# Attention and feed-forward layer on eight cores: bias split moved to an earlier stage, a third x2 buffer and a later order of turns in the output projection

**Profiler page.** How to read it: one execution, slowest core, us unless ns; L and a number is a source line. 1 busy time by engine, 2 the same in 40 slices (tenths; PEclk the granted TensorE clock), 3 DMA queues, 4 the chain that set the end, 5 groups by cost and what they waited for, 6 DMA issues and landing times. The chain is left out here.

```text
span 2708.8 us, 36130 instructions; the slowest of 8 cores (2691.9 to 2708.8 us)
## 1 busy us (share of the span) xinstructions
PE 2441.6 (90%) x11664; PEld 1107.0 (41%) x11664; DVE 1154.7 (43%) x1498; ACT 815.9 (30%) x1380; POOL 534.8 (20%) x471
## 2 busy tenths in 40 slices
PE   4999899997999999999978887579999989999996
PEld 2344344442444444444424444234444434444443
DVE  1101200008888888888858776011121221121123
ACT  0001000003777777777754555000000200000002
POOL 1332243335222222222223545100000000000000
PEclk9999999997999999999989898789999999999998
DMA  8966787745355554555556775872222579322247
GB/s 265 268 155 164 216 242 218 212 130 123 109 152 162 159 157 147 159 157 149 165 172 237 250 260 205 283 252 86 78 70 76 157 266 308 118 70 78 70 155 264
DMA packets 176950, 471.64 MB, mean 174 GB/s; under 512 B 15618, under 2 KB 23938, under 8 KB 163586
## 3 DMA queue, kind: packets, MB, share of 16 engines
q1 hardware_dynamic: 170580, 424.77, 52.0%
q10 hardware_dynamic: 6192, 44.57, 4.3%
HBM read 359.70 MB, written 101.19 MB: 170 GB/s over the span
## 5 line engine op out<-in xcount | busy, mean ns | idle before, releaser
L29 PE MATMUL pf<-wbf,x2T 128*128 128x512 bf16 x4096 | 920.1, 382 | 57.0 <-DMA wbf<-wbb_d 44.6
L487 DVE TENSOR_REDUCE racc<-sS 128x1 f32<-128x1024 f32 x512 | 611.8, 1222 | 69.8 <-PE sS L29 59.8
L29 PEld LDWEIGHTS pf<-wbf,x2T 128*128 128x128 bf16 x4096 | 401.6, 98 | 554.8 <-issue 84.0
L531 ACT ACTIVATE probs<-rb 128x512 bf16<-128x512 f32 x1024 | 547.4, 598 | 166.7 <-PE rb L29 165.8
L966 DVE TENSOR_TENSOR r<-pf,r 128x512 bf16<-128x512 f32 x128 | 86.1, 672 | 757.9 <-PE pf L29 757.7
L29 PE MATMUL pp<-OT,w_bf 128*128 128x512 bf16 x1536 | 359.2, 387 | 46.3 <-DVE w_bf L199 39.5
L29 PE MATMUL rb<-qe,kTa 128*128 128x512 bf16 x1024 | 321.4, 380 | 46.5 <-ACT probs L531 45.1
L29 PE MATMUL sS<-kTa,qm 128*128 128x512 bf16 x1024 | 312.9, 388 | 21.5 <-DVE racc L487 13.9
L29 PE MATMUL a<-probs,V 128*128 128x512 bf16 x1024 | 289.9, 380 | 0.2 <-ACT probs L531 0.2
L139 POOL CAST OT<-xstg 128x2048 bf16<-128x2048 f32 x96 | 181.7, 1893 | 409.7 <-PE pp L29 243.9
L386 POOL CAST wb<-wf 128x512 bf16<-128x512 f32 x256 | 156.7, 613 | 513.3 <-DMA wf<-wbT 512.5
(11 more groups left out here) (67 smaller groups left out, 1136.5 us busy)
## 6 DMA issues: line engine op xcount, KB each, us to landing
xstg<-xrot SPq DMA_DIRECT2D x96, 1024.0 KB, 7.5
wbf<-wbb_d SPq DMA_DIRECT2D x160, 512.0 KB, 3.8
wf<-wbT SPq DMA_DIRECT2D x256, 256.0 KB, 3.3
wbb_d<-wb SPq DMA_DIRECT2D x128, 256.0 KB, 3.5
xt<-xrow SPq DMA_DIRECT2D x16, 2048.0 KB, 9.4
out<-ost ACTq DMA_DIRECT2D x32, 1024.0 KB, 11.3
x2r_d<-xr SPq DMA_DIRECT2D x16, 1024.0 KB, 11.8
x2T_d<-x2t SPq DMA_DIRECT2D x16, 1024.0 KB, 13.5
```

What stands on the lines that cost most here:

```text
L29: return pe.matmul(o, l, r, start=st, stop=sp, skip_group_check=True)
L487: dve.reduce_max(racc[:, (q % 2) * 8 + c:(q % 2) * 8 + c + 1], S[i % 2][:], AX.X, negate=True).then_inc(s_sr, 1)
L531: act.activation(probs[s % 7][:, k * WE:k * WE + WE], R[(s * WE2 + k) % NE][:], AF.Exp).then_inc(s_exp, 1)
```

**Starting point.**

| what | value |
|---|---|
| time, median of 3 runs | 2706.52 us (2705.67 to 2707.32) |
| profiled execution: its own time, its span | 2710.51 us, 2708.8 us |
| spans of the eight cores | 2691.9 to 2708.8 us |
| TensorE busy over the span | 2441.6 us, 90% |
| VectorE, ScalarE, GpSimd busy | 1154.7, 815.9, 534.8 us |
| window 1440 to 1660 us (in `stage_o`): TensorE, VectorE, ScalarE, GpSimd busy | 181.1, 166.2, 116.3, 111.2 of 220 us |
| the same window: granted TensorE clock, DMA rate | 0.93, 242 GB/s |
| start of the last `stage_o` store, start of the first feed-forward load | 1706.38, 1709.56 us |

**Computes.**

```
# x: (4, 4096, 4096); attention with 8 heads of 64, unscaled scores, softmax / sqrt(512)
a   = softmax_attention(x, Wqk, Wv)                 # (tokens, 512)
x2  = layernorm(x + a @ Wo.T + Wo_b)                # 4096 columns
logits  = x2 @ W_router.T                           # 8 experts
combine = top-2 of softmax(logits), renormalised
h    = (x2 @ A_stack) * combine                     # 8 experts x rank 16
out  = layernorm(x2 + x2 @ W_base.T + b_base + 2 * h @ B_stack)
```

**Change tried.** The bias is loaded as 32 x 128 values in the projections' stage, split there by VectorE, and written as bf16 to a DRAM buffer; `stage_o` reads the two finished rows back by one DMA, which the first piece waits for. The load of the V bias in the projections moves from the head of the queue to the ninth chunk. `stage_o` has three `xn` buffers in place of two. Its turns and rank matmuls come one odd piece later, in one running order over tiles; the gate's first part stands behind a tile's sixth addition one tile later, its second part behind the second addition, the copy of the rank rows behind the third addition one tile later; ScalarE's gate exponential stands between the copies.

```diff
@@ stage_qkv
+        bof = wstg[0][0:32, 0:128]
+        bo2 = [wstg[1][0:32, i * 64:i * 64 + 64].bitcast(BF16) for i in range(2)]
...
-                sp.dma_start(bvb[:], K["c_bvB"].ap()).then_inc(d_b, 16)
...
+                    if n == 8:
+                        sp.dma_start(bvb[:], K["c_bvB"].ap()).then_inc(d_b, 16)
+                        sp.dma_start(bof, K["c_bo"].ap()).then_inc(d_bo, 16)
+                    if n == 16:
+                        for i in range(2):
+                            sp.wait_ge(s_bo, 1 + 2 * i)
+                            sp.dma_start(K["bo_d"].ap()[i, :, :], bo2[i]).then_inc(d_bo, 16)
...
+                dve.wait_ge(d_bo, 16)
+                dve.tensor_copy(bo2[0], bof).then_inc(s_bo, 1)
+                dve.wait_ge(s_bo, 1)
+                dve.tensor_tensor(bof, bof, bo2[0], ALU.subtract).then_inc(s_bo, 1)
+                dve.wait_ge(s_bo, 2)
+                dve.tensor_copy(bo2[1], bof).then_inc(s_bo, 1)
@@ stage_o
-        xn = [sb("xn%d" % i, [128, D], BF16) for i in range(2)]
+        xn = [sb("xn%d" % i, [128, D], BF16) for i in range(3)]
...
-                sp.dma_start(bof, K["c_bo"].ap()).then_inc(d_c, 16)
                 load_x(0)
+                sp.wait_ge(s_z, 1)
+                sp.dma_start(bo2[0:2, :].rearrange("i (p n) -> i p n", n=128), K["bo_d"].ap()
+                             ).then_inc(d_bo, 16)
+                load_x(1)
...
-                load_x(1)
-                sp.wait_ge(s_bo, 24)
                 load_x(2)
...
-                    if t == 0:
-                        pe.wait_ge(s_bo, 3 * c + 3)
+                    if n == 0:
+                        pe.wait_ge(d_bo, 16)
...
-                for t in range(NT + 4):
-                    if t >= 4:
-                        turn_hs(t - 4)
+                for t in range(NT + 5):
+                    if t >= 5:
+                        turn_hs(t - 5)
                     for c in range(8):
                         if t < NT:
                             piece(t, c)
-                        if 2 <= t < NT + 2 and c % 2:
-                            turn(t - 2, c // 2)
-                            if c > 1:
-                                ranks(t - 2, c // 2 - 1)
-                    if 2 <= t < NT + 2:
-                        ranks(t - 2, 3)
+                        k = 4 * t + c // 2 - 9
+                        if c % 2 and 0 <= k < 4 * NT:
+                            turn(k // 4, k % 4)
+                        if c % 2 and 0 <= k - 1 < 4 * NT:
+                            ranks((k - 1) // 4, (k - 1) % 4)
...
                 dve.memset(bo2[:], 0.0).then_inc(s_z, 1)
-                dve.wait_ge(s_z, 1)
-                dve.wait_ge(d_c, 16)
-                for c in range(8):
-                    cols = slice(c * 512, c * 512 + 512)
-                    dve.tensor_copy(bohi[:, cols], bof[:, cols]).then_inc(s_bo, 1)
...
-                for t in range(NT + 4):
+                for t in range(NT + 5):
                     for c in range(8):
                         if t < NT:
                             add_x(t, c)
-                        if c == 3 and 3 <= t < NT + 3:
-                            gate_b(t - 3)
+                        if c == 1 and 4 <= t < NT + 4:
+                            gate_b(t - 4)
+                        if c == 2 and t >= 5:
+                            keep_hs(t - 5)
+                        if c == 5 and 3 <= t < NT + 3:
+                            gate_a(t - 3)
                     if t < NT:
                         mean_var(t)
-                    if 2 <= t < NT + 2:
-                        gate_a(t - 2)
-                    if t >= 4:
-                        keep_hs(t - 4)
...
-                    wait_pos(act, s_tr, 4 * (t - 1))
-                    wait_pos(act, s_xr, 4 * (t - 1))
+                    wait_pos(act, s_tr, 4 * (t - 2))
+                    wait_pos(act, s_xr, 4 * (t - 2))
...
-                for t in range(NT + 2):
-                    if t >= 2:
-                        copy_out(t - 2)
+                for t in range(NT + 3):
+                    for k in range(4 * t - 9, 4 * t - 5):
+                        if 0 <= k < 4 * NT:
+                            copy_out(k)
+                        if k == 4 * t - 7 and t >= 3:
+                            gate_exp(t - 3)
                     if t < NT:
                         normalise(t)
-                    if t >= 2:
-                        gate_exp(t - 2)
```

More of the change, by code:

```diff
@@ L97, in stage_qkv @@
     d_b = nc.alloc_semaphore("p_db")
+    d_bo = nc.alloc_semaphore("p_dbo")
+    s_bo = nc.alloc_semaphore("p_bo")
     with ExitStack() as st:
@@ L117, in load_wv @@
                 def load_wv(dc):
+                    if dc == 0:
+                        sp.wait_ge(s_bo, 3)
+                        sp.wait_ge(d_bo, 48)
                     wait_pos(sp, s_wc, 16 + dc - 1)
                     sp.dma_start(wstg[dc % 2][:], w_r[2][:, dc, :]).then_inc(d_wv.sem(dc), 16)
-                sp.dma_start(bvb[:], K["c_bvB"].ap()).then_inc(d_b, 16)
                 for n in range(NX):
@@ L545, in stage_o @@
     s_arc = nc.alloc_semaphore("o_arc")
-    s_bo = nc.alloc_semaphore("o_bo")
+    d_bo = nc.alloc_semaphore("o_dbo")
     s_z = nc.alloc_semaphore("o_z")
@@ L578, in stage_o @@
         hsT = sb("hsT", [128, T], BF16)
-        bof, bohi = xt[2][0:2, :], xr[1][0:2, :]
         st6 = [sb("st6%d" % i, [128, 48], F32) for i in range(2)]
@@ L633, in _ @@
                                      ).then_inc(s_arc, 1)
-                pool.wait_ge(d_c, 32)
+                pool.wait_ge(d_c, 16)
                 for t in range(NT):
@@ L637, in _ @@
                     d_xr.wait(pool, t - 2)
-                    if t == 1:
-                        pool.wait_ge(s_bo, 24)
                     for q in range(4):
                         cols = slice(q * 1024, q * 1024 + 1024)
-                        pool.tensor_tensor(xr[t % 2][:, cols], xn[t % 2][:, cols], bBb[:, cols],
+                        pool.tensor_tensor(xr[t % 2][:, cols], xn[t % 3][:, cols], bBb[:, cols],
                                            ALU.add).then_inc(s_xr, 1)
@@ L663, in turn @@
                         i = pe.transpose(ptr[n % 2][:, j * 128:j * 128 + 128],
-                                         xn[t % 2][:, (8 * q + j) * 128:(8 * q + j) * 128 + 128],
+                                         xn[t % 3][:, (8 * q + j) * 128:(8 * q + j) * 128 + 128],
                                          id16[:])
@@ L762, in _, with copy_out @@
                             add_x(t, c)
-                        if c == 3 and 3 <= t < NT + 3:
-                            gate_b(t - 3)
+                        if c == 1 and 4 <= t < NT + 4:
[4 more added lines that the diff above has]
+                            gate_a(t - 3)
                     if t < NT:
                         mean_var(t)
-                    if 2 <= t < NT + 2:
-                        gate_a(t - 2)
-                    if t >= 4:
-                        keep_hs(t - 4)
             @blk.scalar
             def _(act):
[L774 to L780, removed]
+                def copy_out(n):
+                    t, q = n // 4, n % 4
+                    if q == 0:
+                        d_xt.wait(act, t - 2)
+                    act.wait_ge(s_tr, n + 1)
+                    act.activation(x2t[t % 2][:, q * 1024:q * 1024 + 1024], ptr[n % 2][:], AF.Copy
+                                   ).then_inc(s_te, 1)
                 def normalise(t):
@@ L793, in normalise @@
                     act.wait_ge(s_r, 8 * t + 8)
-                    wait_pos(act, s_tr, 4 * (t - 1))
-                    wait_pos(act, s_xr, 4 * (t - 1))
+                    wait_pos(act, s_tr, 4 * (t - 2))
+                    wait_pos(act, s_xr, 4 * (t - 2))
                     act.wait_ge(s_st, 8 * t + 8)
-                    act.activation(xn[t % 2][:], xt[t % 3][:], AF.Identity, bias=v[:, 3:4],
+                    act.activation(xn[t % 3][:], xt[t % 3][:], AF.Identity, bias=v[:, 3:4],
                                    scale=v[:, 1:2]).then_inc(s_xn, 1)
@@ L1028, in build_program @@
                   ("wbT", [D, D]), ("arT", [D, 136]), ("ballT", [128, D]),
-                  ("xrow", [T, D]), ("c_bo", [2, D]), ("c_bB", [128, D])):
+                  ("xrow", [T, D]), ("c_bo", [32, 128]), ("c_bB", [128, D])):
         K[n] = di(n, sh, F32)
@@ L1037, in build_program @@
     K["wbb_d"] = nc.dram_tensor("wbb_d", [8, 128, 32 * 512], BF16, kind="Internal")
+    K["bo_d"] = nc.dram_tensor("bo_d", [2, 32, 128], BF16, kind="Internal")
     K["hs_d"] = nc.dram_tensor("hs_d", [128, T], BF16, kind="Internal")
@@ L1097 @@
         "c_bk": C(bqk_r[:, :, 1].reshape(4, 128).T),
-        "c_bo": C(np.broadcast_to(bo.reshape(1, D), (2, D))),
+        "c_bo": C(bo.reshape(32, 128)),
         "c_bB": C(np.broadcast_to(bB.reshape(1, D), (128, D))),
```

**Outcome.** Change in run time: -0.82%.

The changed kernel takes 2685.59 us, the median of four runs (2683.16 to 2685.98), against 2706.51 us before: a ratio of 0.9918, with a 95% interval of 0.9903 to 0.9934. That is 20.9 us, 0.4 us inside the end of the range that was forecast and about half of the 39 us that were summed. The slowest core of the profiled execution is now core 0; before it was core 5.

The account below looks back on a forecast made before the run. With the ring between TensorE and VectorE taken apart, VectorE was to bound an output projection tile at about 15 us. Tiles 32, head 9, tail minus 2 summed to 39 us: 2667 us forecast, range 2650 to 2686 us.

Parts of the forecast that it names:

- the 39 us that were summed: Whole kernel: 32 us from the tiles plus 9 at the output projection's head, less 2 at its tail.
- its way to a slower kernel: Output projection: wait behind normalising grows to the old ring's cost, tiles stay 17.7 us, bias rows late; 2712 us, chance 0.02.
- the largest term: Output projection's tiles: some 2.3 us less than before credited to 14 tiles, 32 us.
- The head: Output projection's start: bias split leaves VectorE, first addition waits only for residual and bias rows; 9 us gained.
- The tiles: Output projection: ring taken apart, a tile falls from 17.7 to about 15 us; 2.3 us credited to 14 tiles, 32 us.
- its base: Output projection's tile before the change: 17.7 us, the mean of two steps.
- the step that let TensorE's wait at a tile's fourth piece go free: Output projection: ranks wait for a copy behind ScalarE's normalising, while VectorE does its gate; no cost given.
- what bounds a tile: Output projection: VectorE, 11.0 us additions and statistics plus 3.5 to 4 us gate, aggregate, row copy, gaps; about 15 us.
- The tail: Output projection's end: one more group to turn and copy behind the last piece; 2 us lost.
- The split in the projections: Projections' stage: splitting the bias there is free, since VectorE idles; no us charged.

**Why the prediction was half right.**

The main cause of the measured 20.9 us is twofold. The bias split left the head of the output projection: with that part alone the kernel took 2698.0 to 2699.4 us, a ratio of 0.9964 (0.9948 to 0.9980), so nearly 10 us, and the stage took 295.1 us in place of 303.8. And the gate and the rank rows left the path from one tile to the next, which took away the 26 us that TensorE lost at the heads of tiles. With the turns (the transposes of a tile) put back to their old places and the rest left as changed, the kernel took 2682.5 to 2691.0 us, a ratio of 0.9928 (0.9898 to 0.9958), and the stage 282.9 us, both the same as with the whole change (0.9918 and 282.7 us). On the slowest cores those waits fell by 23.6 us, and TensorE's wait for the copied group grew by 12.5 (from 27.2 to 39.7); the difference is close to the 11.0 us that the tiles gave. The prediction had such a growth, up to the whole cost of the old waits, only in its way to a slower kernel; about half of it came true.

The total came out 0.4 us inside the end of the stated range. That it stayed inside is luck as much as judgement, since the largest term was three times too large.

**The head was right.** The prediction credited 9 us for a first addition that no longer stands behind the split on VectorE. In the mean of eight cores it came 10.0 us after the stage's first load in place of 18.5. The rows of before, core 5, the start of the stage on VectorE (start us, duration us):

```profile
1405.09 3.47 DVE L700 MEMSET bo<- 128x4096 bf16 x1 [1.20 <-PEq L312]
...
1422.88 0.28 DVE L710 COPY bo<-xr 1x512 bf16<-1x512 bf16 x1
1423.19 0.69 DVE L718 TENSOR_TENSOR xt<-po,xt 128x512 f32<-128x512 f32 x1
```

And after, core 0: the bias rows are asked for once the clearing is done, and TensorE, which waits for them, goes on 4.7 us later.

```profile
1394.83 3.47 DVE L716 MEMSET bo<- 128x4096 bf16 x1 [1.21 <-PEq L331]
1398.37 0.28 SPq L623 DMA_DIRECT2D bo<-bo_d  x1
...
1403.08 0.59 PE L29 MATMUL po<-bo,ones 128*128 128x512 bf16 x1 [7.27 <-DMA bo<-bo_d]
...
1403.77 0.69 DVE L724 TENSOR_TENSOR xt<-po,xt 128x512 f32<-128x512 f32 x1 [5.47 <-PE po L29]
```

**The tiles were mis-sized: 32 us forecast, 11.0 measured.** Three things in that term were wrong.

First, its base. The forecast took 2.3 us off 17.7 us a tile. Those 17.7 us were the mean of two steps near the end of the stage; over the later 13 steps of all cores a tile took 16.7 us. That alone is 1 us a tile, or 14 us of the 32.

Second, the step that let TensorE's wait at a tile's fourth piece go free, since VectorE would have its gate to do in that time. The wait was foreseen and given no price. It lasts 2.3 us in a tile, and in most tiles TensorE's granted clock falls behind it from the 2.4 GHz level to the 1.2 GHz level for two pieces, whose four matmuls take 1.5 and 1.9 us in place of 1.03. Two successive tiles with the same wait took 16.55 us at a mean clock of 0.90 and 14.95 us at 1.00. Of 104 tile steps 76 lost the clock and took 16.6 us in the mean; only the 28 that kept it took the forecast 15.0. The kernel before had lost it in 60 of 104.

Third, what bounds a tile. The prediction named VectorE, with 15 us. With the ranks moved one more odd piece later, so that they no longer wait for the copy behind the normalising, most tiles took 13.64 us (13.9 in the mean), VectorE was busy for 12.0 us of it and TensorE for 13.1 to 13.4, and the kernel took 2662.0 and 2664.8 us. The 15 us were thus no limit of VectorE, and that the tiles which kept the clock took just 15.0 us is luck. What held the tile was a ring, a chain of hand-overs that leads from one tile to the next: the normalising on ScalarE (3.8 us), the copy behind it, the ranks, four pieces, the last additions, the statistics, the next normalising. The change broke one ring, through the gate and the rank rows, and left this second one. Moving the ranks took away the long wait and the fall of the clock together, so the 2.3 us that it saved a tile (16.2 to 13.9) are not split between the two by a run.

**The tail was forecast with the wrong sign:** 2 us lost, 2.2 gained (25.3 to 23.1 us). One more group is left behind the last piece, but with the turns at their old places, where that group isn't left, the tail took 23.3 us, so the gain came with the gate and the rank rows and not with the place of the turns. The later groups also run at the higher clock. A group's eight transposes, in the last twelve microseconds of the stage, before (core 5) and after (core 0):

```profile
1698.15 1.06 PE L663 MATMUL ptr<-id,xn 128*128 128x128 bf16 x8
```

```profile
1668.40 0.61 PE L680 MATMUL ptr<-id,xn 128*128 128x128 bf16 x8
```

Why the clock rose there, and how much of the 2.2 us it gave, was not tried.

**The split in the projections was free, as forecast:** the output projection began at 1393.6 us in the mean of the cores, 1396.4 before. The 2.8 us are no part of the forecast. The kernel's first matmul came at 21.8 us in place of 23.3; the load of the V bias, which the change moved from the head of the queue to the ninth chunk, is a likely reason, but no run moves it alone.

**The third `xn` buffer**, to which the prediction gave no term, is worth too little to tell: with two buffers the changed kernel took 2686.8 to 2690.2 us, a ratio of 0.9927 (0.9909 to 0.9945) beside 0.9918 (0.9903 to 0.9934). In the changed kernel the turn that frees the older of two buffers ends 0.54 us before the normalising that would need it.

**What to carry to other kernels.**

Where two engines hand a tile back and forth, follow every chain that leads from one tile to the next and give each its length; a change that breaks the longest gains only the distance to the second. A wait that the other engine covers with work of its own is still not free if TensorE's clock falls behind it: look up how long the matmuls right after such a wait take before it is priced at nothing. And take the time of a tile as the mean of all steps on several cores, not of two rows.

**What the runs showed of the hardware.**

The same wait did not always cost the clock: 2.34 us in each of two successive tiles, a mean clock of 0.90 in the one and 1.00 in the other. With the ranks one more odd piece later that wait was gone, the clock stayed at 0.99 or more in 94 of 104 tile steps, where 28 had kept it, and in two successive tiles of core 5 transfers ran at 308 and 311 GB/s, where 252 and 238 had been used.

The gate's last small multiplication on VectorE took 0.83 us in the mean before and 1.20 after. In the changed kernel, core 0, it took 0.23 us in five of 16 cases and 1.04 to 2.21 in the other eleven, and in each of the eleven GpSimd's addition ran beside it. Two cases:

```profile
1591.59 0.23 DVE L752 TENSOR_SCALAR gat<-gat 128x8 f32<-128x8 f32 x1
1591.74 8.43 POOL L659 TENSOR_TENSOR xr<-xn,bBb 128x1024 bf16<-128x1024 bf16 x4 [7.85 <-DMA x2r_d<-xr]
...
1607.88 8.42 POOL L659 TENSOR_TENSOR xr<-xn,bBb 128x1024 bf16<-128x1024 bf16 x4 [7.71 <-DMA x2r_d<-xr]
...
1608.12 1.93 DVE L752 TENSOR_SCALAR gat<-gat 128x8 f32<-128x8 f32 x1
```

Where VectorE started first it took 0.23 us. Where GpSimd had started 0.24 us earlier, VectorE's instruction ended at 1610.05, and the first of GpSimd's four additions, a quarter of 8.42 us, at about 1609.99. The Trainium skill says in "SBUF — State Buffer", section "Who interferes with whom", that VectorE and GpSimd share a port pair as an exclusive lock, that VectorE's two-port modes, which it says tensor_scalar can enter, need that pair, and that whichever issues first holds it for its whole instruction while the other blocks; these rows agree with it. It did not set the tile's time here: the tile with the multiplication of 0.23 us and the one with 1.93 us both took 16.5 us.
